# Retention: queries and keys roped as one operand, with wider copies and masks

**Trace summary.** How to read it: one execution, slowest core, us unless ns; L and a number is a source line. 1 busy time by engine, 2 the same in 40 slices (tenths; PEclk the granted TensorE clock), 3 DMA queues, 4 the chain that set the end, 5 groups by cost and what they waited for, 6 DMA issues and landing times.

```text
span 1866.3 us, 33368 instructions
## 1 busy us (share of the span) xinstructions
PE 1648.3 (88%) x11440; PEld 1448.5 (78%) x11440; DVE 1111.9 (60%) x2756; ACT 962.6 (52%) x1685; POOL 1049.3 (56%) x918
## 2 busy tenths in 40 slices
PE   6999998998998899998887798999959789989967
PEld 4777777776787688888767787898958779889866
DVE  4555754554676687555646656957635455656635
ACT  3555552365664545345635545556635356656634
POOL 0000770187486058757780018777788888888860
PEclk9999998999998999999888998999979999999989
DMA  4433446636242102684346665222159964353430
GB/s 135 168 119 119 155 132 183 195 87 188 86 134 75 57 32 87 165 183 99 100 126 201 179 179 109 55 69 89 63 113 249 224 133 79 57 112 46 79 52 12
DMA packets 245841, 220.47 MB, mean 118 GB/s; under 512 B 20784, under 2 KB 215728, under 8 KB 245680
## 3 DMA queue, kind: packets, MB, share of 16 engines
q0 software_dynamic: 64128, 63.75, 16.7%
q1 hardware_dynamic: 95632, 87.47, 15.9%
q10 hardware_dynamic: 85920, 67.12, 11.3%
HBM read 102.38 MB, written 115.88 MB: 117 GB/s over the span
## 4 chain that ended last, share of the span: by engine, by line
PE 40%; POOL 32%; DVE 10%; issue 10%; DMA 4%; ACT 3%; ACTq 0%; SPq 0%; POOLq 0%; DVEq 0%
POOL yk L607 22%; POOL rows_in L566 9%; PE psum L1534 5%; PE psum L1545 5%; PE psum L1638 5%; PE psum L1767 3%; PE psum L1596 2%; PE psum L1662 2%; PE psum L1757 2%; PE psum L1627 2%; PE psum L1704 2%; PE psum L1793 1%; DMA xe<-rows_in 1%; PE psum L1746 1%; PE psum L1786 1%
## 5 line engine op out<-in xcount | busy, mean ns | idle before, releaser
L607 POOL DMA_INDIRECT yk<-rows_out,slots x384 | 583.0, 1518 | 225.1 <-issue 115.8
L566 POOL DMA_INDIRECT rows_in<-sc,slots x384 | 403.5, 1051 | 118.0 <-issue 88.4
L907 ACT ACTIVATE qT<-psum 128x512 f32<-128x512 f32 x256 | 140.1, 594 | 144.5 <-PE psum L1757 139.8
L1401 DVE TENSOR_TENSOR v<-psum,causal 128x512 f32<-128x512 f32 x128 | 87.7, 690 | 203.9 <-PE psum L1767 203.9
L869 ACT COPY xT<-psum 128x512 f32<-128x512 f32 x256 | 144.7, 592 | 103.6 <-PE psum L1748 97.3
L1757 PE MATMUL psum<-ident,xT 128*128 128x128 f32 x1024 | 142.5, 285 | 62.5 <-ACT qT L907 62.3
L1746 PE MATMUL psum<-w_hi,x_hi 128*128 128x512 f32 x384 | 171.6, 447 | 16.1 <-DVE x_lo L1377 9.8
L1757 PEld LDWEIGHTS psum<-ident,xT 128*128 128x128 f32 x1024 | 121.9, 146 | 78.2 <-issue 71.4
L1638 PE MATMUL psum<-gu,xeT 128*128 x928 | 160.9, 319 | 0.0
L1748 PE MATMUL psum<-w_hi,x_lo 128*128 128x512 f32 x384 | 155.1, 404 | 0.0
L773 ACT COPY xeT<-psum 128x512 f32<-128x512 f32 x116 | 67.9, 585 | 167.8 <-PE psum L1627 167.4
(11 more groups left out here) (182 smaller groups left out, 3415.5 us busy)
## 6 DMA issues: line engine op xcount, KB each, us to landing
xe<-rows_in SPq DMA_DIRECT2D x116, 264.0 KB, 3.6
rows_out<-ye ACTq DMA_DIRECT2D x116, 256.0 KB
rows_in<-gu SPq DMA_DIRECT2D x44, 480.0 KB
sc<-d_xn POOLq DMA_DIRECT2D x32, 256.0 KB, 3.3
rows_in<-sc,slots POOLq DMA_INDIRECT x384
yk<-rows_out,slots POOLq DMA_INDIRECT x384, 3.5
rows_in<-gu SPq DMA_DIRECT2D x11, 432.0 KB, 6.1
xa<-L_attn_X SPq DMA_DIRECT2D x8, 512.0 KB, 5.0
```

What stands on the lines that cost most here:

```text
L566: nc.gpsimd.indirect_dma_start(rows_in[layer][part_h], bass.IndirectOffsetOnAxis(ap=slots[layer][b][:, j:j + 1], axis=0), sc[at][:, t, :], ...
L607: nc.gpsimd.indirect_dma_start(back_place(layer, b)[:, t, :], None, rows_out[layer][part_of(b)], bass.IndirectOffsetOnAxis(ap=slots[layer] ...
L907: nc.scalar.activation(dst[:, h * BANK:(h + 1) * BANK], bank[2 + j % 2], ACT.Silu).then_inc(t_tT, 1)
```

**Old kernel.**

- timed runs: median 1866.33 us, 1864.54 to 1867.73
- the profiled execution, its own time: 1868.15 us
- its span: 1866.3 us
- PE busy: 1648.3 us, 88%
- PEld busy: 1448.5 us, 78%
- DVE busy: 1111.9 us, 60%
- ACT busy: 962.6 us, 52%
- POOL busy: 1049.3 us, 56%
- PE idle ahead of the transposes (L1757), ended by ScalarE's silu (L907): 62.3 us, 25 times, longest 15.6 us
- chain that ended last, by engine: PE 40%, POOL 32%, DVE 10%, issue 10%, DMA 4%, ACT 3%

**Computes.**

```python
Q = _rope(_to_scores(X_Q, W_Q)); K = _rope(_to_scores(X_Q, W_K)); V = _to_scores(X_Q, W_V)
Q, K, V = silu(Q), silu(K), silu(V)
D = where(diff >= 0, GAMMA ** max(diff, 0), 0.0)
A = einsum('bhqc,bhkc->bhqk', Q, K) * D
out = swapaxes(A, -2, -1) @ V          # then summed over the heads, group-normed
```

**Modification.** Queries and keys now lie side by side in one tile, so that the rope runs as three operations on 16 heads rather than twice three on 8. The masking of the products is one operation for both halves, and the second half of the products goes to bank 3 rather than 2. ScalarE takes the keys out in one copy after both their projections, applies silu to the values in one operation after both of theirs, to the first pair of transposes in one operation after both, and copies the state in one. The query halves are still taken one by one, and now ahead of the next `x_hi`. The tensor engine's list is unchanged apart from the bank.

```diff
--- before.py
+++ after.py
@@ -160,15 +160,16 @@
         dn0 = flat(gu1)[:, E0 * 2 * F0:E0 * (2 * F0 + D)].rearrange("p (e f) -> p e f", f=D)
 
 
-        xT = [sb(f"xT{i}", [P, T]) for i in range(2)]
-        qT = [sb(f"qT{i}", [P, T]) for i in range(2)]
+        both = lambda v: [v[:, i * T:(i + 1) * T] for i in range(2)]
+        xT_both, qT_both = sb("xT", [P, 2 * T]), sb("qT", [P, 2 * T])
+        xT, qT = both(xT_both), both(qT_both)
         v0 = [sb(f"v0{i}", [P, NT, D]) for i in range(2)]
         pr = [sb(f"pr{i}", [P, T]) for i in range(2)]
         pT = [sb(f"pT{i}", [P, T]) for i in range(2)]
         rp = xT
         rQT, rKT = qT
         rA = flat(v0[0])
-        rsn = flat(v0[1])[:, 0:H * ROPE].rearrange("p (h d) -> p h d", d=ROPE)
+        rsn = flat(v0[1])[:, 0:2 * H * ROPE].rearrange("p (h d) -> p h d", d=ROPE)
         rQ, rV = pr, pT
         x_hi = sb("x_hi", [P, 2, P], F32R)
         x_lo = sb("x_lo", [P, 2, P], F32R)
@@ -358,7 +359,7 @@
         gu, dn, wr = [gu0, gu1], [dn0, dn1], [wr0, wr1]
         CHUNK = lambda i: NT - 1 - i
         ranks_ps = bank[7]
-        product_bank = (4, 2)
+        product_bank = (4, 3)
         n_groups = [n // GRP for n in n_tiles]
         mix_order = [k for kind, k in ORDER if kind == "M"]
 
@@ -868,13 +869,26 @@
                         act.wait_ge(t_q, states(b, i) // 2)
                     nc.scalar.copy(rp[j // 2][:, (j % 2) * BANK:(j % 2 + 1) * BANK], bank[j % 2]).then_inc(t_raw, 1)
 
+                def take_keys(b, i):
+                    n = b * NT + i
+                    act.wait_ge(t_proj, 6 * n + 4)
+                    if n:
+                        act.wait_ge(t_t, 4 * n)
+                        act.wait_ge(t_q, states(b, i) // 2)
+                    nc.scalar.copy(rp[1], psum[:, 0:2 * BANK]).then_inc(t_raw, 2)
+
                 def silu_v(b, i):
                     n = b * NT + i
                     if n >= 2:
                         act.wait_ge(t_o, n - 1)
-                    for h in range(2):
-                        act.wait_ge(t_proj, 6 * n + 5 + h)
-                        nc.scalar.activation(rV[n % 2][:, h * BANK:(h + 1) * BANK], bank[h], ACT.Silu).then_inc(t_v, 1)
+                    act.wait_ge(t_proj, 6 * n + 6)
+                    nc.scalar.activation(rV[n % 2][:], psum[:, 0:2 * BANK], ACT.Silu).then_inc(t_v, 2)
+
+                def silu_t(b, i):
+
+                    act.wait_ge(t_t, 4 * (b * NT + i) + 2)
+                    nc.scalar.activation(qT_both[:].rearrange("p (u d) -> p u d", u=2)[:, :, 0:BANK],
+                                         psum[:, 2 * BANK:4 * BANK].rearrange("p (u d) -> p u d", u=2), ACT.Silu).then_inc(t_tT, 2)
 
                 def silu_q(b, i):
                     n = b * NT + i
@@ -884,12 +898,12 @@
                         act.wait_ge(t_g, states((n - 1) // NT, (n - 1) % NT))
                     nc.scalar.activation(rQ[n % 2][:], rp[0][:], ACT.Silu).then_inc(t_q, 1)
 
-                def state_out(b, i, h):
-
-                    act.wait_ge(t_g, states(b, i) + h + 1)
+                def state_out(b, i):
+
+                    act.wait_ge(t_g, states(b, i) + 2)
                     if b * NT + i:
                         act.wait_ge(t_o, b * NT + i)
-                    nc.scalar.copy(rS[(i + 1) % 2][:, h * BANK:(h + 1) * BANK], bank[5 + h]).then_inc(t_gs, 1)
+                    nc.scalar.copy(rS[(i + 1) % 2], psum[:, 5 * BANK:7 * BANK]).then_inc(t_gs, 2)
 
                 chunk_hi(*chunks[0])
                 chunk_hi(*chunks[1])
@@ -901,18 +915,19 @@
                     n = b * NT + i
                     if i == 0:
                         work = beside("R", b)
-                    for j in range(4):
+                    silu_t(b, i)
+                    for j in (2, 3):
                         act.wait_ge(t_t, 4 * n + j + 1)
-                        dst, h = (rQT, rKT)[j % 2], j // 2
-                        nc.scalar.activation(dst[:, h * BANK:(h + 1) * BANK], bank[2 + j % 2], ACT.Silu).then_inc(t_tT, 1)
+                        nc.scalar.activation((rQT, rKT)[j % 2][:, BANK:], bank[2 + j % 2], ACT.Silu).then_inc(t_tT, 1)
+                    if m + 1 < len(chunks):
+                        take_half(*chunks[m + 1], 0)
+                        take_half(*chunks[m + 1], 1)
                     if m + 2 < len(chunks):
                         chunk_hi(*chunks[m + 2])
                     if m + 1 < len(chunks):
-                        for j in range(4):
-                            take_half(*chunks[m + 1], j)
+                        take_keys(*chunks[m + 1])
                     if i + 1 < NT:
-                        state_out(b, i, 0)
-                        state_out(b, i, 1)
+                        state_out(b, i)
                     if m + 1 < len(chunks):
                         silu_v(*chunks[m + 1])
                         if chunks[m + 1][1] + 1 < NT:
@@ -1376,31 +1391,33 @@
                         dve.wait_ge(t_proj, 6 * (n - 1))
                     tt(x_lo[:, n % 2, :], xTr[b % 2][:, c * P:(c + 1) * P], x_hi[:, n % 2, :], ALU.subtract).then_inc(t_lo, 1)
 
-                def rope(b, i, k):
+                def rope(b, i):
+
                     n, c = b * NT + i, CHUNK(i)
-                    dve.wait_ge(t_raw, 4 * n + 2 * k + 2)
-                    x = rp[k][:].rearrange("p (h d) -> p h d", h=H)[:, :, 0:ROPE]
+                    dve.wait_ge(t_raw, 4 * n + 4)
+                    x = xT_both[:].rearrange("p (h d) -> p h d", h=2 * H)[:, :, 0:ROPE]
                     pairs = lambda v: v.rearrange("p h (i two) -> p h i two", two=2)
                     swapped = pairs(x)[:, :, :, ::-1]
-                    sn = sin[:, c, :].rearrange("p (i two) -> p i two", two=2).unsqueeze(1).to_broadcast([P, H, ROPE // 2, 2])
+                    sn = sin[:, c, :].rearrange("p (i two) -> p i two", two=2).unsqueeze(1).to_broadcast([P, 2 * H, ROPE // 2, 2])
                     link(tt(pairs(rsn), swapped, sn, ALU.mult))
-                    link(tt(x, x, cos[:, c, :].unsqueeze(1).to_broadcast([P, H, ROPE]), ALU.mult))
-                    tt(x, x, rsn, ALU.add).then_inc(t_rope, 1)
-                    dve.wait_ge(t_rope, 2 * n + k + 1)
+                    link(tt(x, x, cos[:, c, :].unsqueeze(1).to_broadcast([P, 2 * H, ROPE]), ALU.mult))
+                    tt(x, x, rsn, ALU.add).then_inc(t_rope, 2)
+                    dve.wait_ge(t_rope, 2 * n + 2)
 
                 def decayed(b, i):
                     n, c = b * NT + i, CHUNK(i)
                     dve.wait_ge(t_v, 2 * n + 2)
                     nc.vector.tensor_scalar(rV[n % 2][:], rV[n % 2][:], decay[:, c:c + 1], None, ALU.mult).then_inc(t_vs, 1)
 
-                def causal_part(b, i, h):
+                def causal_part(b, i):
+
                     n = b * NT + i
-                    dve.wait_ge(t_a, 2 * n + h + 1)
+                    dve.wait_ge(t_a, 2 * n + 2)
                     if n:
                         dve.wait_ge(t_o, n)
-                    tt(rA[:, h * BANK:(h + 1) * BANK].rearrange("p (h k) -> p h k", h=HB),
-                       bank[product_bank[h]].rearrange("p (h k) -> p h k", h=HB),
-                       causal[:].unsqueeze(1).to_broadcast([P, HB, P]), ALU.mult).then_inc(t_am, 1)
+                    tt(rA.rearrange("p (u h k) -> p u h k", u=2, h=HB)[:, ::-1, :, :],
+                       psum[:, product_bank[1] * BANK:(product_bank[0] + 1) * BANK].rearrange("p (u h k) -> p u h k", u=2, h=HB),
+                       causal[:].unsqueeze(1).unsqueeze(1).to_broadcast([P, 2, HB, P]), ALU.mult).then_inc(t_am, 2)
 
                 def retained(b, i):
                     c = CHUNK(i)
@@ -1416,14 +1433,12 @@
 
                 chunk_lo(*chunks[0])
                 chunk_lo(*chunks[1])
-                rope(*chunks[0], 0)
-                rope(*chunks[0], 1)
+                rope(*chunks[0])
                 decayed(*chunks[0])
                 for m, (b, i) in enumerate(chunks):
                     if i == 0:
                         work = beside("R", b)
-                    causal_part(b, i, 0)
-                    causal_part(b, i, 1)
+                    causal_part(b, i)
                     if i in RANKS_R.get(b, {}):
                         router_ranks(1, RANKS_R[b][i])
                     if b in ROW_R and i == ROW_R[b][0]:
@@ -1431,8 +1446,7 @@
                     if m + 2 < len(chunks):
                         chunk_lo(*chunks[m + 2])
                     if m + 1 < len(chunks):
-                        rope(*chunks[m + 1], 0)
-                        rope(*chunks[m + 1], 1)
+                        rope(*chunks[m + 1])
                     if i in RANKS_R.get(b, {}):
                         router_values(1, RANKS_R[b][i])
                     for s in range(4):
```

**Forecast.** It took TensorE as the bound inside a retention chunk. It reckoned 11 x 1.2 + 3 = 16 us, less 6 us for VectorE's gain, with some stalls partly hidden: plus 8 us, giving 1874 us, range 1861 to 1886.

**Effect.** New time over old: 1.0319, so slower.

The changed kernel took 1929.3 us at the median (1924.28 to 1931.57), against 1867.03 us for the kernel before, timed beside it. The ratio is 1.0319, with a 95% interval of 1.0297 to 1.0342: 3.2% slower, about 62 us. A profiled execution of it spans 1929.8 us; before, 1866.3 us.

What follows compares the result with a forecast made beforehand.

Steps and rivals of the forecast that it cites:

- the direction: Whole kernel: slower by over 0.2% at chance 0.62, within 0.2% at 0.21, faster at 0.17.
- the late start: VectorE's rope in a chunk waits for the one key copy and ends near 1628.7, 1.1 us later than before.
- the first chunk of a group: At each group's start, the first chunk was to pay about 1 us.
- the last one of a batch inside a group: A batch's last chunk, when it falls within a group, was to pay another 1 us.
- other chunks with no side work beside them: In a plain chunk TensorE asks for the roped queries only later, so the later rope was to cost nothing.
- ScalarE's busy time: ScalarE's copies: next to nothing gained in busy time, since two adjacent copies of 512 columns already overlap.
- the count of the chunks that pay: Over the whole kernel, only some 11 stalls and three group starts were to count.
- 16 less 6: Whole kernel: 16 us lost at stalls and group starts, less 6 us gained where VectorE works without pause.
- the price of one: Each counted stall at TensorE's second pair of transposes was to cost 1.2 us.
- up to 0.5 us in a few stalls: At the second transposes' stalls, waiting for both silus was to add up to 0.5 us more.
- a gain of 6 us for chunks in which VectorE works without pause: In about ten chunks where VectorE never pauses, 0.6 us each was to be saved, 6 us in all.
- GpSimd takes over and absorbs: From about 1050 us gathers carry the chain; the 15.57 us stall at 1806 absorbs what TensorE loses before it.

Runs made afterwards that it cites:

- run 72: Not a run's label: of the 1024 transposes of a run, 72 began at 1.2 GHz in the kernel before and 115 in the changed kernel.

**Why the prediction was wrong.**

**The main cause of the outcome.** The merged rope can start only when the keys have been copied out too, and the engines behind it run their lists in order. VectorE idles 69.7 us in 59 chunks for the key copy, about 1.2 us each, and ends the rope 1.2 us later. Its side work moves with it, then ScalarE's table loads and silus, then TensorE's second pair of transposes. With the six rope operations left as they were and only their start held back until all four halves were copied, the kernel took 1895.67 us, 28 us over the kernel before. With ScalarE's silu of the queries held as well until the keys were roped, it took 1906.9 us, plus 39. In that kernel the rope ends 1.22 us and the silu of the queries starts 1.90 us later than before; with the whole change it is 1.20 and 1.83 us. The merged rope alone took 1905.11 us, plus 35, and with the single key copy 1919.84 us, plus 50. Of the whole 62 us, then, 39 are the price of the late rope and the hold. The slower gathers of GpSimd add about 10 (222.1 against 211.9 us for the last 128), and the merged first silu about 11: alone it took 1880.44 us. That these parts add, to 60 of 62 us, is argued and not shown.

**Right: the direction and the late start.** The prediction said that the rope would start later and end about 1.1 us later, though its operations would be shorter. The trace shows 1.20 us at the median. The three operations take 1.22 to 1.23 us each, as forecast, but there luck had a part: the ratio was taken from ScalarE's rows, of a copy and a silu, not from VectorE's. VectorE's busy time fell by 35.6 us while the kernel grew. It also holds that the first chunk of a group pays about 1 us (TensorE's stall there went from 0.34 to 1.26 us), that the last one of a batch inside a group does (11.6 to 12.9 us), and that other chunks with no side work beside them pay nothing: those of 13.2 us stayed at 13.2, but for one of 13.5.

**Wrong, at no cost to the sum: ScalarE's busy time.** The prediction said that ScalarE would gain next to nothing in busy time, since adjacent copies overlap already. It fell by 26.0 us. Only some pairs were issued back to back (1.07 to 1.09 us together, against 1.00 to 1.03 merged); the key copies, the value silus and the state copies took about 0.59 us each, against 1.01 to 1.02 us for one merged. The time bought nothing, as ScalarE was not the bound.

**Wrong: the count of the chunks that pay.** The prediction let about 11 stalls and three group starts count, taken from the stalls that the trace before showed. But a chunk without a stall need not have a microsecond to spare. In the seven periods of batch 0 (from the end of one chunk's last matmul to the next's) the trace before has three stalls and the trace after six. All seven periods were longer, together by 14.9 us (117.1 against 102.2). TensorE's waits for the silu from 470 us to the first chunk of batch 1 went from 9.0 us in 5 stalls to 21.7 in 8. Of the 21 periods in the three early batches 15 grew by 0.9 us or more. In all, these batches cost 41.6 us, where 16 less 6 had been reckoned.

**Wrong: the price of one.** 1.2 us was reckoned; batch 0's periods paid 2.1 each (14.9 / 7), and the 15 that grew 2.0. Two terms were missing or too small. First, ScalarE itself is held: its silu of the queries needed only the roped queries and never waited for VectorE; now it waits for the keys, 40.7 us in 52 cases, and in order behind it stand table loads of 1.28 us and the work between them. In the run made for this hold it cost 11 us more, with intervals that just overlap. Second, the merged silu adds at a stall the wait for the second transposes' silu; it was priced at up to 0.5 us in a few stalls, and cost 11 us alone.

This chunk of batch 0 shows both, ACT alone, first before, then after:

```profile
512.10 1.07 ACT L869 COPY xT<-psum 128x512 f32<-128x512 f32 x2
...
517.19 1.23 ACT L877 ACTIVATE pT<-psum 128x512 f32<-128x512 f32 x2 [0.17 <-PE psum L1748]
518.32 1.05 ACT L885 ACTIVATE pr<-xT 128x1024 f32<-128x1024 f32 x1
519.39 1.28 ACT L628 ACT_TABLE_LOAD   x1
...
522.97 1.06 ACT L907 ACTIVATE qT<-psum 128x512 f32<-128x512 f32 x2
524.36 1.09 ACT L907 ACTIVATE qT<-psum 128x512 f32<-128x512 f32 x2 [0.32 <-PE psum L1757]
```

```profile
516.61 1.08 ACT L870 COPY xT<-psum 128x512 f32<-128x512 f32 x2
...
522.62 1.02 ACT L885 ACTIVATE pT<-psum 128x1024 f32<-128x1024 f32 x1 [0.41 <-PE psum L1762]
524.30 1.06 ACT L899 ACTIVATE pr<-xT 128x1024 f32<-128x1024 f32 x1 [0.66 <-DVE xT L1404]
525.37 1.28 ACT L629 ACT_TABLE_LOAD   x1
...
528.96 1.00 ACT L890 ACTIVATE qT<-psum 128x1024 f32<-128x1024 f32 x1
530.77 1.08 ACT L921 ACTIVATE qT<-psum 128x512 f32<-128x512 f32 x2 [0.81 <-PE psum L1771]
```

From the copy of the query halves to the silu of the queries it was 6.22 us and is 7.69; to the second pair of silus it was 12.26 and is 14.16. Of the first 1.5 us, 0.7 arise before the hold: ScalarE's silu of the values (into pT) ended 6.32 us after that copy began and now ends 7.03 us after it. Then ScalarE waits 0.66 us for the last rope operation. The other 0.4 us are the merged silu: TensorE's transposes start only when it has ended, and ScalarE then waits 0.81 us for them, not 0.32.

**Wrong: a gain of 6 us for chunks in which VectorE works without pause.** It did not show. In the stretch of batch 0 VectorE was busy 4.35 us less and the stretch was 17.4 us longer: where VectorE had seemed full, it now idles in front of the rope.

**Half right: GpSimd takes over and absorbs.** The prediction said that from about 1050 us GpSimd's gathers carry the chain, so that TensorE's losses there do not count. Part of this is borne out. TensorE's delay grew from 41 us at the end of batch 2 to 58 at the end of batch 4, and was 47 at the end of the first chunk of batch 5, behind the mixture stage between them. Between the end of batch 2 and the start of the last 128 gathers the delay grew by only 9.1 us, and the stall that had been 15.57 us shrank to 10.1. The late rope's price, too, arises early: with the late start and the hold the delay was 37.5 us at the end of batch 2 and 42.4 at the end of the kernel.

But by the two traces the whole change lost some 22 us behind batch 2, where nothing had been reckoned, and of these 10.2 us are the gathers' own pace, which the prediction took as given. The last 128 took 1735 ns each against 1655 (128 x 80 ns). Such gathers make up 65.9% of the chain that ended last from 1380 us on. Their mean was 1707 ns or more in every kernel with the merged rope and at most 1675 ns in every one without, and the added time lies in the gathers that overlap a rope operation (1.72 us on average before, 1.99 after), not in the others (1.61 and 1.60). The GPSIMD Engine Reference of the Trainium skill says in its section Key points that GpSimd shares its SBUF interfaces with VectorE and contends with VectorE instructions that have two SBUF inputs. The trace agrees with that: both inputs of each rope operation lie in SBUF, while ten gathers beside the equally long mask, which has an input in PSUM, took 1.54 to 1.55 us.

**Not foreseen: the clock.** TensorE's 11440 matmuls were busy 19.4 us longer, and its granted clock fell from 0.95 to 0.93 of 2.4 GHz over batch 0, and from 0.942 to 0.938 over the span. It fell at stalls: at the stall of 12.67 us that ended at 926.0 us the granted clock was at 1.2 GHz, and it was back at 2.4 by 929.3. The eight transposes behind this stall took 1.94 us together, the eight ahead of it 1.04. Of the 1024 transposes of a run 72 began at 1.2 GHz before and 115 after; they took 422 to 424 ns, the others 274 to 275. A part of the stalls' price is thus slow matmuls behind a stall; how much of the 62 us it is, no run separated. The Trainium skill's page TensorE: Matmul & The Clock Gate, section What's actually happening, describes these two levels and an idle engine's fall to the lower one, in keeping with that.

**Open.** How the price follows from the lateness is not settled. With the rope alone merged, the rope ends 0.7 us late and costs 35 us, nearly as much as the unmerged rope that ends 1.2 us late with ScalarE held (39 us). Yet with everything changed but the merged rope and the merged first silu the rope ends 0.6 us late too, and the kernel took 1880.18 us, only 10 to 14 more. The slower gathers make up some of the difference (218.5 us with the rope alone merged, against 212.9 with the late start and the hold, and 213.7 with everything but the merged rope and first silu), and so does the silu of the queries, which starts 1.2 us late with the rope alone merged and 0.8 us in that other kernel. The rest was not taken apart.

**What to carry to other kernels.**

Before two operations on an in-order engine are merged, ask when the last input of the merged one comes and who uses the first result. Here 0.6 us of VectorE time was saved per chunk, and an overlap of about one microsecond with ScalarE's copies was given away, with two engines' queued side work behind it. Count as payers all chunks that have less time to spare than the shift, not only those that stall already. When another engine carries the chain late in the kernel, check also whether the change makes that engine slower.

**What the runs showed of the hardware that was not expected.**

A pair of ScalarE operations on 512 columns that run back to back (1.07 to 1.09 us together) takes hardly more than one on 1024 (1.00 to 1.03 us), so merging them frees less than 100 ns, while it delays the first half's user. Where the second of the pair had to wait, merging freed more busy time (two state copies of 0.59 us became one of 1.02), and the kernel was no faster for it. VectorE's do not overlap so: 0.69 us for 512 columns and 1.22 to 1.23 for 1024.

GpSimd's indirect gathers go with how VectorE's work is cut. The rope in six operations of 0.69 us leaves the last 128 gathers at a mean of 1655 to 1675 ns; in three of 1.23 us, with less VectorE time in all, at 1707 to 1735 ns. A gather that overlaps a rope operation took 1.72 us on average before and 1.99 us after.
